# A recurrent layer and its experts on one core: gate before decay, the first feed-forward product in halves, expert weights issued in another order

### What is the reference?

```python
# recurrent part: s
h = rms_norm(x, ln1_w)
r, k, v = xr @ Wr, xk @ Wk, xv @ Wv          # xr.. = h + (previous token's h - h) * mu_r..
g = silu(xg @ Wg)
decay = exp(-exp(w0 + tanh(xw @ wA) @ wB))
def step(S, inps):
    kv = kt[..., :, None] * vt[..., None, :]
    o = einsum('bhk,bhkv->bhv', rt, S + u[None, :, :, None] * kv)
    S = dt[..., None] * S + kv
    return (S, o)
o = group_norm(o) * gn_w + gn_b
x = x + (o * g) @ Wo
h2 = rms_norm(x, ln2_w)
s = x + gelu(h2 @ ffn_w1) @ ffn_w2            # 128 -> 512 -> 128
# expert part: m
scores = sigmoid(h @ gate_w.T)
topk_score, topk_ids = top_k(scores.T, 512)   # 16 experts
xin = h[topk_ids]
up, g = einsum(xin, up_w) + up_b, einsum(xin, gw) + gb      # 128 -> 512
eo = einsum(silu(g) * up, down_w) + down_b                  # 512 -> 128
m = zeros.at[topk_ids].add(eo * topk_score) + shared_expert(x)
```

### Which lines change?

- ScalarE takes the gate of a segment before its decay. Two of the four quarters of the first feed-forward product, and their Gelu, stay in step 7; the other two move to step 0 of the next period. The copy of the transposed h2 moves ahead of the expert's Silu in step 6.
- VectorE forms a segment's own term (`own`) before the scan of step 7, and in step 7 the column before the expert's hidden product.
- The weights of an expert are loaded by two functions with semaphores of their own. Gate and up weights wait for the products of the expert two before, and those of the odd expert are issued ahead of the spread of the values.
- In the last period the last expert's down product comes ahead of the first feed-forward product, fills two banks (pY and pO) with a signal after every second block, and is scaled and scattered block by block.

```diff
--- before.py
+++ after.py
...
@@ -346,15 +349,19 @@
 
             @block.sync
             def _(sp):
-                def load_expert(e):
+                def load_gu(e):
+
+                    if e >= 2:
+                        after(sp, gu_made, (e - 1) * NF)
+                    sp.dma_start(wx[:, e % 2, 0:2, :], d["ex_gu"][e:e + 1]
+                                 .rearrange("o p a f -> (o p) a f")).then_inc(gu_loaded[e % 2], 16)
+
+                def load_dn(e):
 
                     if e >= 2:
                         after(sp, y_made, e - 1)
-                    buf = e % 2
-                    sp.dma_start(wx[:, buf, 0:2, :], d["ex_gu"][e:e + 1]
-                                 .rearrange("o p a f -> (o p) a f")).then_inc(w_loaded[buf], 16)
-                    sp.dma_start(wx[:, buf, 2, :], d["ex_dn"][e:e + 1]
-                                 .rearrange("o p f -> (o p) f")).then_inc(w_loaded[buf], 16)
+                    sp.dma_start(wx[:, e % 2, 2, :], d["ex_dn"][e:e + 1]
+                                 .rearrange("o p f -> (o p) f")).then_inc(dn_loaded[e % 2], 16)
 
                 def spread_v(c):
 
@@ -393,19 +400,22 @@
                     sp.dma_start(moe_sum[c * SEG:(c + 1) * SEG, :].rearrange("(b p) c -> p b c", p=P),
                                  y[:, c % 2, :, :]).then_inc(sum_set[c % 2], 16)
                 sp.wait_ge(list_ready, 1)
-                load_expert(0)
-                load_expert(1)
+                for e in range(2):
+                    load_gu(e)
+                    load_dn(e)
                 sp.wait_ge(table_written, TABLE)
                 for p in range(1, NSEG + 1):
                     e0 = 2 * (p - 1)
+                    if p >= 2:
+                        load_gu(e0 + 1)
                     if p + 1 < NSEG:
                         spread_v(p + 1)
                     if p >= 2:
-                        load_expert(e0 + 1)
-                    if p >= 2:
+                        load_dn(e0 + 1)
                         reload_x(p - 2)
                     if e0 + 2 < E:
-                        load_expert(e0 + 2)
+                        load_gu(e0 + 2)
+                        load_dn(e0 + 2)
                 reload_x(NSEG - 1)
                 after_kv(sp, NSEG - 1, DK)
                 sp.wait_ge(dram_written, 16 * NB * E)
@@ -451,9 +461,12 @@
 
                 def scatter(e, *blocks):
 
-                    after(pool, y_ready, e + 1)
+                    if e < E - 1:
+                        after(pool, y_ready, e + 1)
                     after(pool, dram_written, e * 16 * NB)
                     for q in blocks:
+                        if e == E - 1:
+                            pool.wait_ge(last_ready, q + 1)
                         G.indirect_dma_start(moe_sum[:, :],
                                              bass.IndirectOffsetOnAxis(ap=idx[:, e * NB + q:e * NB + q + 1], axis=0),
                                              y[:, e % 2, q, :], None, compute_op=ALU.add).then_inc(dram_written, 16)
@@ -753,6 +766,16 @@
                     V.tensor_tensor(y[:, e % 2, :, :], pY[:, :].rearrange("p (b c) -> p b c", b=NB),
                                     xg[e % EP][:, :, e + D:e + D + 1].to_broadcast([P, NB, P]),
                                     ALU.mult).then_inc(y_ready, 1)
+
+                def scale_last():
+
+                    e = E - 1
+                    after(v, dram_written, e * 16 * NB - 16 * NB)
+                    for b in range(NB):
+                        v.wait_ge(last_made, b // 2 + 1)
+                        half = pY if b < NB // 2 else pO
+                        V.tensor_scalar(y[:, e % 2, b, :], half[:, b * P:(b + 1) * P], xg[e % EP][:, b, e + D:e + D + 1],
+                                        None, ALU.mult).then_inc(last_ready, 1)
 
                 def scores():
 
@@ -885,8 +908,12 @@
                         n = DK * (p - 1) + i
                         e, f = n // NF, n % NF
                         ahead = p == 1 and 1 <= i < NRS
+                        if i == 7 and c < NSEG:
+                            own(c)
                         if not ahead:
                             scan(p, i)
+                        if i == 7:
+                            column(p, i)
                         if i == 0:
                             sum_o(p - 1)
                         if n == 0:
@@ -906,11 +933,9 @@
                             scale_y(e - 1)
                         if i == 4:
                             residual(p - 1)
-                        if i == 7 and c < NSEG:
-                            own(c)
                         if n == 0:
                             column(p, NRS - 1)
-                        elif i != 1 and not ahead:
+                        elif i not in (1, 7) and not ahead:
                             column(p, i)
                         if i == 2 and p >= 2:
                             block_out(p - 2)
@@ -937,8 +962,8 @@
                     if i == 4:
                         residual(last)
                 hid_step(*prev(NSTEP))
+                scale_last()
                 block_out(last)
-                scale_y(E - 1)
                 v.wait_ge(x_again, 16 * NSEG)
                 v.wait_ge(taken["FO"], NSEG)
                 for c in range(NSEG + 1):
@@ -1012,8 +1037,9 @@
                 def h2_out(c):
                     take("H2", c, h2T[:, :], ACT.Copy, scale=vec[:, LN2:LN2 + 1])
 
-                def gelu(c):
-                    for f in range(NF):
+                def gelu(c, half):
+
+                    for f in (2 * half, 2 * half + 1):
                         after(act, made["F"], c * NF + f + 1)
                         A.activation(gl[:, f, :], pR[F_BANK[f]][:, :], ACT.Gelu).then_inc(taken["F"], 1)
 
@@ -1122,6 +1148,10 @@
                     for i in range(DK):
                         n = DK * (p - 1) + i
                         e, f = n // NF, n % NF
+                        if i == 0 and p >= 2:
+                            gelu(p - 2, 1)
+                        if i == 6 and not tail:
+                            h2_out(p - 1)
                         if n:
                             silu_step(e, f)
                         if f == 2 and e + 1 < E:
@@ -1145,12 +1175,14 @@
                             rms(p - 1)
                         if c < NSEG:
                             if i == 5:
+                                gate_next(c)
                                 decay(c)
-                                gate_next(c)
-                        if i == (5 if tail else 6):
+                        if i == 5 and tail:
                             h2_out(p - 1)
-                        if i == (6 if tail else 7):
-                            gelu(p - 1)
+                        if i == 7:
+                            gelu(p - 1, 0)
+                            if tail:
+                                gelu(p - 1, 1)
                 for c in range(NSEG):
                     act.wait_ge(fin_loaded[c], 16)
                     A.activation(silu_all[:, c], m_all[:, c], ACT.Silu).then_inc(act_ready, 1)
@@ -1219,10 +1251,10 @@
                         ins = X.transpose(pR[BANK["H2"]][:, b * P:(b + 1) * P], h2[:, b, :], ident[:, :])
                     ins.then_inc(made["H2"], 1)
 
-                def ff1(c, *before):
+                def ff1(c, half, *before):
 
                     after(pe, taken["H2"], c + 1)
-                    for f in range(NF):
+                    for f in (2 * half, 2 * half + 1):
                         if f == 1:
                             waits(pe, before)
                         if f >= 2:
@@ -1337,7 +1369,7 @@
                 def expert_step(e, f):
                     if f == 0:
                         after(pe, xT_ready, e + 1)
-                        after(pe, w_loaded[e % 2], e // 2 * 32 + 32)
+                        after(pe, gu_loaded[e % 2], e // 2 * 16 + 16)
                     after(pe, hid_ready, e * NF + f - 1)
                     rhs = xinT[:, e % 2, :]
                     X.matmul(pG[f % 2][:, :], wx[:, e % 2, 0, f * P:(f + 1) * P], rhs, start=True, stop=True)
@@ -1348,11 +1380,16 @@
                     after(pe, hid_ready, e * NF + NF)
                     after(pe, xT_ready, min(e + 2, E))
                     after(pe, y_ready, e)
+                    after(pe, dn_loaded[e % 2], e // 2 * 16 + 16)
                     for b in range(NB):
+                        half = pO if e == E - 1 and b >= NB // 2 else pY
                         for f in range(NF):
-                            ins = X.matmul(pY[:, b * P:(b + 1) * P], hid[:, f, b * P:(b + 1) * P],
+                            ins = X.matmul(half[:, b * P:(b + 1) * P], hid[:, f, b * P:(b + 1) * P],
                                            wx[:, e % 2, 2, f * P:(f + 1) * P], start=(f == 0), stop=(f == NF - 1))
-                    ins.then_inc(y_made, 1)
+                        if e == E - 1 and b % 2:
```

(59 more changed lines are left out.)

### What does the profiler show before the change?

One profiled execution on the slowest core, in us unless ns is written; L12 is line 12 of the kernel. 1 busy time (PEld: TensorE's weight loads), 2 busy tenths in 40 slices (PEclk: granted clock), 3 DMA queues, 4 the chain that ended last, 5 costly groups with the idle time before them and its releaser, 6 DMA issues.

```text
span 567.0 us, 6287 instructions
## 1 busy us (share of the span) xinstructions
PE 450.0 (79%) x2106; PEld 263.0 (46%) x2106; DVE 400.8 (71%) x799; ACT 256.9 (45%) x396; POOL 280.2 (49%) x205
## 2 busy tenths in 40 slices
PE   1868778776746889987988998998799899999900
PEld 1443435444532444653753554374365455566600
DVE  7587999988953696596689579659757847725106
ACT  3484443231113465536456455542745555546403
POOL 4960852440029663657277185455717627623340
PEclk9977999998897798998999999899899999999965
DMA  8206760000251831762483193176238304332238
GB/s 224 70 1 151 202 149 0 1 2 19 75 178 50 190 72 25 174 167 36 94 188 79 46 237 83 27 161 176 40 75 206 80 16 105 80 85 33 20 63 251
DMA packets 46784, 55.70 MB, mean 98 GB/s; under 512 B 4832, under 2 KB 39072, under 8 KB 45728
## 3 DMA queue, kind: packets, MB, share of 16 engines
q1 hardware_dynamic: 35488, 46.37, 30.9%
q0 software_dynamic: 11264, 8.92, 10.4%
HBM read 42.43 MB, written 12.85 MB: 97 GB/s over the span
## 4 chain that ended last, share of the span: by engine, by line
PE 59%; ACT 16%; DVE 10%; issue 6%; POOL 5%; DMA 3%; POOLq 0%; SPq 0%; DVEq 0%; ACTq 0%
PE pY L1353 9%; PE pG L1343 8%; PE pU L1344 7%; PE pR L1170 4%; PE pR L1238 4%; PE pO L1196 3%; PE pY L1260 3%; PE pR L1230 2%; PE pG L1249 2%; ACT second L1041 2%; PE pR L1183 2%; PE pU L1250 2%; POOL second L448 2%; ACT L1018 2%; PE pR L1211 2%
## 5 line engine op out<-in xcount | busy, mean ns | idle before, releaser
L457 POOL DMA_INDIRECT moe_sum<-y,idx x64 | 114.9, 1796 | 134.0 <-DVE y L753 119.4
L1041 ACT ACTIVATE second<-pG,ex_bias 128x512 f32<-128x512 f32 x64 | 44.0, 688 | 103.7 <-PE pU L1344 103.6
L557 DVE TENSOR_TENSOR_SCAN state<-dec,state 128x512 f32<-128x512 f32 x64 | 86.3, 1348 | 1.2 <-POOL state L436 1.2
L1343 PE MATMUL pG<-second 128*128 128x512 f32 x128 | 72.5, 650 | 10.8 <-issue 7.0
L746 DVE SCALAR_TENSOR_TENSOR second<-pU,ex_bias,second 128x512 f32<-128x512 f32 x64 | 47.2, 739 | 41.8 <-PE pY L1353 25.9
L1344 PE MATMUL pU<-second 128*128 128x512 f32 x128 | 67.3, 608 | 0.0
L1353 PEld LDWEIGHTS pY<-second 128*128 128x128 f32 x512 | 59.6, 192 | 7.2 <-issue 6.7
L448 POOL DMA_INDIRECT second<-row_table,idx x32 | 38.1, 1190 | 45.1 <-DVE idx L737 36.1
L1353 PE MATMUL pY<-second 128*128 128x128 f32 x512 | 59.8, 275 | 0.0
L566 DVE TENSOR_TENSOR rs<-r,state 128x512 f32<-128x512 f32 x64 | 47.6, 744 | 0.2
L465 POOL TENSOR_TENSOR second<-second 128x512 f32<-128x512 f32 x16 | 20.7, 1298 | 42.3 <-ACT second L1025 42.3
(11 more groups left out here) (168 smaller groups left out, 799.1 us busy)
## 6 DMA issues: line engine op xcount, KB each, us to landing
state<-v_dram SPq DMA_DIRECT2D x8, 2048.0 KB, 12.6
second<-in_ex_gu SPq DMA_DIRECT2D x16, 512.0 KB, 3.2
second<-in_ex_dn SPq DMA_DIRECT2D x16, 256.0 KB, 3.5
row_table<-xa SPq DMA_DIRECT2D x8, 288.0 KB, 8.5
state<-in_x SPq DMA_DIRECT2D x4, 512.0 KB, 5.7
v_dram<-v_sb SPq DMA_DIRECT2D x8, 256.0 KB
moe_sum<-y SPq DMA_DIRECT2D x8, 256.0 KB, 2.3
xa<-in_x SPq DMA_DIRECT2D x8, 256.0 KB, 14.4
```

Of the source, the lines that this page charges most:

```text
L457: G.indirect_dma_start(moe_sum[:, :], bass.IndirectOffsetOnAxis(ap=idx[:, e * NB + q:e * NB + q + 1], axis=0), y[:, e % 2, q, :], None, co ...
L557: V.tensor_tensor_scan(kvS[:, i, 1:SEG + 1], dec[c % 2], kvS[:, i, 1:SEG + 1], kvS[:, i, 0:1], ALU.mult, ALU.add).then_inc(scan_done, 1)
L1041: A.activation(sg[:, f % 2, :], pG[f % 2][:, :], ACT.Silu, bias=ex_bias[:, 0, e * NF + f:e * NF + f + 1]).then_inc(sg_ready, 1)
L1343: X.matmul(pG[f % 2][:, :], wx[:, e % 2, 0, f * P:(f + 1) * P], rhs, start=True, stop=True)
```

### What were the times without the change?

| | |
|---|---|
| median of 3 runs | 567.56 us (567.38 to 568.19) |
| the profiled execution's own time | 568.85 us, span 567.0 us |
| TensorE (PE) busy | 450.0 us, 79% |
| VectorE (DVE) busy | 400.8 us, 71% |
| ScalarE (ACT) busy | 256.9 us, 45% |
| GpSimd (POOL) busy | 280.2 us, 49% |
| granted clock of TensorE, mean of the span | 0.931 |

### Did it help?

Run time went down by 6.6%.

The changed kernel takes 530.31 us (529.1 to 530.96, 4 runs) against 567.47 us of the kernel before in the same comparison: a ratio of 0.934, 95% interval 0.9322 to 0.9359, 37.2 us less. The profiled execution's span is 528.5 us against 567.0.

A forecast was written before the change was run, and what follows sets the result against it. The prediction took TensorE to bound the kernel where the change acts; 23.7 + 6.8 + 7.0 + 7.7 = 45.2 us (522.4 us), of which about seven eighths, 39.5 us, were kept: 528 us, range 519 to 541 us.

The forecast's parts named there:

- three waits in the middle: TensorE's waits from 210 to 540 us: 13.5 us before headones, 7.8 us before feed-forward products, 7.0 us before a gate product.
- The clock: After the wait before the headones product (L1183), granted clock 0.58 for 4.1 us costs 1.7 us more, counted six times.
- The gate ahead of the decay: Headones product (L1183) no longer waits for two Exp, a table load and the Silu: six times 2.25 + 1.7, 23.7 us.
- The halves: First feed-forward product split; state sum and expert step fill TensorE's standstill: about 6.8 of 7.8 us, last segment keeps its wait.
- the unnamed wait: Before a gate product (L1343), five waits, read as odd expert's weights behind the 2 MB spread; loading them ahead returns 7.0 us.
- The tail: Last down product no longer behind both feed-forward products; its scatter could start at 532.5 instead of 540.22 us, 7.7 us earlier.
- The eighth held back: Of 45.2 us, 39.5 kept, for ScalarE's Silu table reload behind the decay and VectorE's smaller slack in a shorter block.
- the full sum: All terms, 23.7 + 6.8 + 7.0 + 7.7 = 45.2 us, giving 522.4 us if nothing new appears.
- The strongest rival: Later expert Silu or late spread makes TensorE wait over 6 us per block, with clock drops: about 572 us; slower 0.03.

### Why was the prediction right, and where its terms were off?

**Outcome and cause.** The forecast was 528 us with a range of 519 to 541, faster; measured were 530.31 us against 567.47. The kernel was bounded by TensorE's order of work, and the time came from three waits in the middle and one at the end: between 210 us and the last segment's variance product TensorE idles 4.5 us instead of 27.5 (22.9 us less), and its products take 7.1 us less because the clock no longer falls; the tail is 8.5 us shorter. Together that is the 38.5 us between the profiled spans. The largest of the three waits was the one for the gate: 13.5 us in six waits before the product with the head ones, all gone, with the low clock behind them. The kernel before with the gate's order alone changed took 14.2 us less. No run takes back VectorE's new order in step 7, the semaphores that were split, or the place of the value projection behind the centring of the output, so their shares are not known.

**The clock.** The forecast charged 1.7 us of low clock to each of six waits, 10.2 us. That step failed in its count, though the mechanism exists: the granted clock was 0.58 for 4.1 us behind one such wait and is 1.00 throughout this stage after. But the kernel before fell to the level of 0.5 (1.2 GHz) only behind five of the six; the price of a fall, 1.7 us, was right, and five make 8.5 us. TensorE's busy time fell by 7.1 us and not 8.5, since the same products show 1.4 us more at full clock than before. With the decay put first again in the changed kernel the same six waits of 2.25 us came back and only one was followed by a low stretch; that kernel took 540.55 us, 10.2 us more, where the forecast counts 23.7 us for the gate and its clock. With the first feed-forward product whole again, two of six waits of 2.41 us were followed by a fall. The clock's fall was thus no fixed price of a wait of this length. It also varied between executions of one kernel: seven of the kernel before had mean clocks of 0.926 to 0.938 and took 569.08 to 565.20 us. The Trainium skill ("TensorE: Matmul & The Clock Gate", Part 1) says that the throttled state is the default, that activity lifts it, and that the number of slow products before the rise differs from run to run of one kernel. No run here counts that rise; what these traces show to vary is the fall, with five in six waits in one kernel and one in six in another.

**The gate ahead of the decay.** That the product no longer waits for two Exp, a table load and the Silu was right: the 13.5 us fell to nothing. That nothing else on ScalarE stands in the way held in the changed kernel, but not for the gate's order alone. In the kernel before with the gate moved alone, the copy of h2 came behind the reloaded Silu table and made six new waits of 7.9 us, and the kernel took 553.05 us, 14.2 us less than before. The changed kernel has that copy ahead of the Silu and none of these waits; no run has those two lines alone, so that the copy's place removes them is argued from the order in the trace. ScalarE's table loads did not grow in number (56 in both kernels) but moved; a load takes 1.28 us in these traces, and in one period of the kernel before the decay's last Exp ended at 400.76 us and the gate's Silu began at 402.07, 1.31 us later. The Trainium skill ("ScalarE: Activation LUTs", What ACT_TABLE_LOAD costs) adds a drain of about 1.38 us to a load of about 1.28 us; the load agrees, no such drain is seen between the decay's Exp and the gate's Silu here, and the measurement decides.

**The halves.** The forecast took 6.8 of the 7.8 us of waits before the third quarter of the first feed-forward product and left the last segment its wait of 1.0 us. All eight are gone, the last segment's too. No run adds the halves alone to the kernel before. In the changed kernel they are worth more: with the product whole again it took 541.64 us, 11.3 us more. Its wait grew from 1.0 to 2.4 us in six periods, since with the gate early a load of the Silu table (1.28 us), two Silu and a copy run without a pause ahead of the load for the Gelu, and two falls of the clock came with it. The early gate needs the halves.

**The weights.** The reading of the unnamed wait as weights behind the 2 MB spread was right: with the spread first again it came back with 8.6 us. Its price was not 7.0 us but 3.4 us (533.74 us), and 1.4 us between the two profiled executions. Most of it falls into periods whose length VectorE sets: three of the first four kept theirs within 0.07 us.

**The tail.** 7.7 us forecast; the scatter of the last expert starts 7.5 us earlier against the one before it, since it now waits only for that one to land. The product put last again costs 7.4 us (537.72 us). What follows the last scatter is 1.0 us shorter, which was not forecast and whose cause no run shows.

**The eighth held back.** Of 45.2 us summed the forecast kept seven eighths, 39.5; measured were 37.2. The eighth was a guess at new waits, and that it came out near is in part luck. Of the missing 8.0 us the sixth fall of the clock, which never was, explains 1.7, new or remaining waits 4.4 (27.3 us of idle time counted, 22.9 gained) and the same products' longer busy time 1.4, while the tail gave 0.8 more; the other 1.3 is that the two profiled spans differ by 38.5 us and the medians by 37.2. VectorE had been named as the engine with less slack, and it is the new limit: with 3.6 us of its work a period left out (the mixes of five segments) the kernel takes 521.69 us, and the three periods that could show it fall from 43.4 to 44.1 us to 41.3 us. (That this is near the 522.4 us of the full sum is chance, as it leaves work out.) Part of what VectorE needs is new: four of its scans take 2.40 to 3.07 us instead of 1.28. In a kernel whose third period had a scan of 3.08 instead of 2.41 us that period took 44.08 instead of 43.45 us. If each microsecond counts so, the four cost about 5 us (an estimate: 3 x 1.1 + 1.8).

The strongest rival, new waits of over 6 us in every period that make the kernel slower, did not come.

### What carries over to other kernels?

When one engine in a fixed order bounds a kernel, sum its waits over the stage by cause; here that named the places where nearly all of the time came from, with 45.2 us for a gain of 37.2. But the parts that were undone one by one cost 10.2, 11.3, 3.4 and 7.4 us and not their waits' sums of 13.5, 6.8, 7.0 and 7.7: waits mask each other, and a reorder on a helper engine (here the early gate, which puts a table load ahead of the next Silu) pushes back all that stands behind it, so move that too. Read the engine with the second highest share before you trust the last few microseconds: a limit that waits behind the first can show as "busy" on the first engine, and openly only in the period's length. Here TensorE's 193 products of a period showed 42.5 us busy where VectorE set the period and 41.7 us, at the same clock of 1.00, where the gate's wait did.

### What did the runs show of the hardware that was not expected?

The clock, as told: equal waits of 2.25 us, with and without a fall to the lower level, and 1.7 us for each fall in every kernel that had one.

From 200 us on the scan on VectorE takes 1.28 us in every call of the kernel before, but 2.40 to 3.07 us in four of the kernel after. (In the first stage both kernels have some of 1.36 to 2.28 us.) Each of the four overlaps the subtraction of the shifted segment on GpSimd:

```profile
342.69 1.61 POOL L438 TENSOR_TENSOR xx<-hT 128x512 f32<-128x512 f32 x1
...
343.00 2.40 DVE L570 TENSOR_TENSOR_SCAN state<-dec,state 128x512 f32<-128x512 f32 x1
...
346.18 1.05 PE L1228 MATMUL pO<-rs,selv 128*32 128x512 f32 x2 [0.41 <-DVE rs L579]
```

The state product and TensorE's sum of the states wait for it. In the kernel before the same subtraction began 0.30 us behind a scan's start (307.51 against 307.21) and the scan kept its 1.28 us while the subtraction took 1.81 instead of 1.61 us. In the run with the mixes cut the scans had ended 0.8 us before the subtraction in the second to fourth period. Who starts first does not decide it alone: in the kernel after the subtraction starts first by about 0.3 us in three of the four cases, but the scan of 3.07 us had started 0.36 us ahead of it (255.45 against 255.81). The Trainium skill ("GPSIMD Engine Reference", 1. Specifications) says that the two engines share their SBUF interfaces and contend when a VectorE instruction has two SBUF inputs. The scan has two, and the four slow scans agree with it; that a scan kept its time in the kernel before does not follow from it alone. No run moved the subtraction by itself, so the cause of the slow scans stays open. They lengthen VectorE's work by about 1.1 us in three periods and 1.8 us in one, and a period by about as much, as the scan of 3.08 us in a period of 44.08 us shows.
